# A recommender tower on one core: other issue of the x0 stores, folded layer sums, and a last tile on two engines

**Trace summary.** The page is one execution under the profiler, slowest core; times in us unless marked ns, Lnnn a source line. Parts: engine busy times, 40 slices in busy tenths (PEclk is TensorE's granted clock), DMA queues, the critical chain, the costliest instruction groups (busy, mean ns, idle before and its releaser), DMA issues.

```text
span 373.5 us, 4537 instructions
## 1 busy us (share of the span) xinstructions
PE 337.8 (90%) x1774; PEld 142.9 (38%) x1774; DVE 298.7 (80%) x169; ACT 106.6 (29%) x207; POOL 293.5 (79%) x159
## 2 busy tenths in 40 slices
PE   5776878998997699999997899999998999998996
PEld 5666622332321133533341234433422344332445
DVE  6961159889985999899959999899689988995810
ACT  0002224247005500561037002630291016405102
POOL 5777787779988999889988998898366954699740
PEclk9896999999999999999999999999999999999999
DMA  6796999999799999999799999997999999900000
GB/s 151 180 275 172 216 256 251 250 214 278 204 246 248 248 256 259 252 246 239 185 243 241 249 251 260 260 261 194 246 248 247 249 250 251 252 26 1 0 2 0
DMA packets 42009, 78.03 MB, mean 209 GB/s; under 512 B 16227, under 2 KB 24688, under 8 KB 41922
## 3 DMA queue, kind: packets, MB, share of 16 engines
q1 hardware_dynamic: 23962, 71.44, 77.6%
q10 hardware_dynamic: 14346, 5.36, 5.8%
q0 software_dynamic: 3680, 0.95, 2.2%
HBM read 75.56 MB, written 5.35 MB: 217 GB/s over the span
## 4 chain that ended last, share of the span: by engine, by line
PE 53%; POOL 19%; issue 8%; DMA 8%; DVE 7%; ACT 3%; SPq 1%; ACTq 0%; DVEq 0%
PE y_ps L658 43%; POOL emb L374 10%; POOL pz L397 9%; DMA ring<-x_dram 6%; DVE z L451 4%; PE m_ps L745 2%; PE m_ps L736 2%; ACT x_ps L521 2%; DMA emb<-in_tbl,idx 1%; DVE z L424 1%; ACT xdup L527 1%; DVE z L447 1%; PE x_ps L678 1%; PE m_ps L737 1%; PE t_ps L688 1%
## 5 line engine op out<-in xcount | busy, mean ns | idle before, releaser
L451 DVE TENSOR_TENSOR z<-x_ps,ring 128x2048 f32<-128x2048 f32 x83 | 184.2, 2280 | 4.2 <-PE y_ps L658 3.5
L397 POOL TENSOR_TENSOR pz<-xdup,ring 128x2048 f32<-128x2048 f32 x36 | 163.2, 4567 | 29.0 <-ACT xdup L527 21.3
L658 PE MATMUL y_ps<-z,wl 128*64 128x512 f32 x736 | 168.9, 595 | 12.1 <-DVE z L451 6.0
L374 POOL DMA_INDIRECT emb<-in_tbl,idx x115 | 129.4, 1125 | 36.5 <-issue 34.1
L658 PEld LDWEIGHTS y_ps<-z,wl 128*64 128x64 f32 x736 | 51.0, 137 | 115.9 <-issue 99.9
L424 DVE TENSOR_TENSOR z<-left,ring 128x2048 f32<-128x2048 f32 (+1 forms) x24 | 49.5, 2080 | 32.6 <-DMA ring<-x_dram 16.8
L658 PE MATMUL y_ps<-pz,wl 128*64 128x512 f32 x288 | 68.2, 594 | 1.8 <-POOL pz L397 1.7
L521 ACT ACTIVATE x_ps<-y_ps 64x512 f32<-64x512 f32 x64 | 36.5, 570 | 90.8 <-PE y_ps L658 90.0
L658 PE MATMUL y_ps<-z,w0s 128*64 128x512 f32 x160 | 36.9, 598 | 6.6 <-DVE z L424 6.6
L658 PEld LDWEIGHTS y_ps<-pz,wl 128*64 128x64 f32 x288 | 20.1, 137 | 44.4 <-issue 34.5
L527 ACT ACTIVATE xdup<-y_ps 64x512 f32<-64x512 f32 x60 | 35.5, 591 | 0.9
(11 more groups left out here) (59 smaller groups left out, 122.6 us busy)
## 6 DMA issues: line engine op xcount, KB each, us to landing
ring<-x_dram SPq DMA_DIRECT2D x122, 512.0 KB, 16.5
left<-x_dram SPq DMA_DIRECT2D x7, 512.0 KB, 13.2
x_dram<-x0t ACTq DMA_DIRECT2D x8, 256.0 KB, 3.3
emb<-in_tbl,idx POOLq DMA_INDIRECT x115, 7.6
w_h<-in_L_rec_W ACTq DMA_DIRECT2D x2, 512.0 KB, 12.5
wl<-w_h SPq DMA_DIRECT2D x4, 256.0 KB
wt<-in_W_top SPq DMA_DIRECT2D x2, 384.0 KB, 6.6
w_h<-in_L_rec_W ACTq DMA_DIRECT2D x2, 336.0 KB, 15.3
```

What stands on the lines that cost most here:

```text
L374: pool.indirect_dma_start(out=emb[:, tile % 2, DIM * t:DIM * (t + 1)], out_offset=None, in_=tables[t], in_offset=bass.IndirectOffsetOnAxis ...
L397: pool.tensor_tensor(out=pz[:, unit.index % PZR, :, :], in0=xdup[:, source.spread, None, :].broadcast_to([P, UNIT, PC]), in1=ring[:, slot, ...
L451: op = dve.tensor_tensor(out=z[:, unit.index % ZR, :, :], in0=x_ps[:, source.spread, None, :].broadcast_to([P, UNIT, PC]), in1=ring[:, slo ...
L658: op = pe.matmul(y_ps[HID * c:HID * (c + 1), bank, :], weights, products[:, CH * c:CH * (c + 1)], start=start, stop=stop)
```

**Starting point.**

| | before |
|---|---|
| time, median of 3 runs | 374.74 us (374.5 to 376.03) |
| time of the profiled execution | 375.35 us |
| span of its trace | 373.5 us |
| TensorE busy | 337.8 us (90%) |
| VectorE busy | 298.7 us (80%) |
| GpSimd busy | 293.5 us (79%) |
| ScalarE busy | 106.6 us (29%) |
| DMA traffic | 78.03 MB, mean 209 GB/s |
| matrix products of layers 1 and 2 that VectorE feeds | 736 rows, 168.9 us, 595 ns each |
| products of VectorE from the ring (2048 columns) | 83, 2280 ns each |
| products of GpSimd | 36, 4567 ns each |

**Task.**

```python
def _L0_rec_ref(embeddings, W0, W1, W2):
    x0 = embeddings                      # (512, 32, 16)
    xk = x0
    outs = []
    for W in (W0, W1, W2):               # (32, hk, 64)
        xk = jax.nn.relu(jnp.einsum('bmd,bhd,mhk->bkd', x0, xk, W))
        outs.append(jnp.sum(xk, axis=2))
    return jnp.concatenate(outs, axis=1)
e = jnp.stack([tbl_0[ids[:, 0]], ..., tbl_31[ids[:, 31]]], axis=1)
z = _L0_rec_ref(e, L0_rec_W0, L0_rec_W1, L0_rec_W2)
h = jnp.concatenate([z.reshape(z.shape[0], -1), dense_ctx], axis=1)     # (512, 208)
h = jnp.maximum(h @ W_top1 + b_top1, 0.0)                               # (512, 512)
h = jnp.maximum(h @ W_top2 + b_top2, 0.0)                               # (512, 256)
y = h @ W_top3
```

**Modification.**

- GpSimd, not ScalarE, issues the stores of x0 for tiles 1 to 3: tile 1 after the gathers of job (1, 0), tiles 2 and 3 behind the unit at position 3 of jobs (2, 2) and (2, 4). There are four stores to a tile where there were three, in runs of 2 KB where they had 512 bytes. To get the runs, TensorE transposes each tile by eight matrix products, each on every eighth column, where it made four transposes; for tiles 2 and 3 this stands before unit 1 of (2, p), not before unit 5.
- The two halves of `zin` are added before the first top layer: ScalarE moves one half to the other's partitions (`move`), VectorE adds (`fold`), and `mlp1` has 8 matrix products to a tile where it had 16.
- The last tile has top layers of its own: half of the first layer's products stand before the last unit of job (2, 7), the sum of layer 2 of pair 6 is taken earlier, that of pair 7 alone after the job, and ScalarE and VectorE share the activations of both hidden layers.

```diff
-TRANSPOSE_AT, DENSE_AT, MLP3_AT = 5, 4, 1
+TRANSPOSE_AT, DENSE_AT, MLP3_AT = {2: 1, 3: 1}, 4, 1
...
-        dense_t = sb("dense_t", [DENSE, P])
+        moved = sb("moved", [P, 2, P])
+        top = sb("top", [P, 2, P])
...
-        wt1 = sb("wt1", [P, 3, TOP1])
-        wt1d = sb("wt1d", [DENSE, TOP1])
+        wt1 = sb("wt1", [P, TOP1])
+        wt1e = sb("wt1e", [HID + DENSE, TOP1])
+        wt1l = sb("wt1l", [P, TOP1])
...
+        LAST_BANK = JOBS[2, PAIRS - 2].bank
+        last1_ps = (m_ps, y_ps[:, LAST_BANK, :].rearrange("p (q b) -> p q b", b=P))
+        last_zin = emb[:, 0, 0:P]
+        last2_ps = (t_ps[:, 0, :], x_ps[:, 0, 0:P])
...
-            sp.wait_ge(x0_stored, 16 * STORES)
+            sp.wait_ge(x0_stored, 16 * FIRST_STORES)
...
-                    sp.wait_ge(x0_stored, 16 * STORES * (p // 2 + 1))
+                    sp.wait_ge(next_stored, 16 * STORES * (p // 2))
...
+            def store_x0(tile):
+                pool.wait_ge(x0t_ready, tile + 1)
+                base, rest = tile * X0ROWS * ROW, X0ROWS - 2 * FIELDS
+                if tile == 0:
+                    for row in (0, FIELDS):
+                        pool.dma_start(bass.AP(x0_dram, base + row * ROW, [[P, P], [8 * ROW, 4], [1, P]]), x0t[:, :, :]).then_inc(next_stored, 16)
+                    pool.dma_start(bass.AP(x0_dram, base + 2 * FIELDS * ROW, [[P, rest * DIM], [1, P]]), x0t[0:rest * DIM, 0, :]).then_inc(next_stored, 16)
+                    return
+                for row in (0, FIELDS):
+                    pool.dma_start(bass.AP(x0_dram, base + row * ROW, [[CH, 2], [PC, 2 * FIELDS], [1, CH]]),
+                                  x0t.rearrange("p q b -> p (q b)")).then_inc(next_stored, 16)
+                for up in range(2):
+                    pool.dma_start(bass.AP(x0_dram, base + 2 * FIELDS * ROW + up * CH, [[PC, 2 * rest], [1, CH]]),
+                                  x0t[HID * up:HID * up + 2 * rest, :, :].rearrange("p q b -> p (q b)")).then_inc(next_stored, 16)
...
+                        if layer == 2 and p in (2, 4) and unit.pos == POOL_AT[layer, p][0]:
+                            store_x0(p // 2 + 1)
...
+                    if (layer, p) == (1, 0):
+                        store_x0(1)
...
+            def fold(n, part):
+                if part == 0:
+                    dve.wait_ge(moved_ready, 3 * n - 1)
+                    dve.wait_ge(zin_ready, 3 * n - 1)
+                    if n > 1:
+                        dve.wait_ge(h1_mm, n - 1)
+                    dve.tensor_tensor(out=top[0:HID, 0, :], in0=zin[0:HID, 0, :], in1=moved[0:HID, 0, :], op=ALU.add)
+                    dve.tensor_tensor(out=top[HID:P, 0, :], in0=zin[HID:P, 1, :], in1=moved[HID:P, 0, :], op=ALU.add).then_inc(top_ready, 1)
+                else:
+                    dve.wait_ge(moved_ready, 3 * n)
+                    dve.wait_ge(zin_ready, 3 * n)
+                    dve.tensor_tensor(out=top[0:HID, 1, :], in0=zin[0:HID, 2, :], in1=moved[0:HID, 1, :], op=ALU.add).then_inc(top_ready, 1)
+            def last_sum(part, p):
+                dve.wait_ge(xs_ready, JOBS[2, p].number + 1)
+                dve.wait_ge(h1_mm, TILES - 1)
+                dve.tensor_reduce(out=last_zin if part else zin[:, 2, :], in_=xs[:, ODD if part else 2, :].rearrange("p (d b) -> p b d", b=P),
+                                  op=ALU.add, axis=AX.X).then_inc(zin_ready, 1)
+            def last_top1():
+                dve.wait_ge(last1_mm, 2)
+                for m in range(2):
+                    dve.tensor_scalar(out=h1[:, 2 + m, :], in0=last1_ps[1][:, m, :], scalar1=bt1[:, 2 + m:3 + m], scalar2=0.0,
+                                      op0=ALU.add, op1=ALU.max).then_inc(last1_ready[1], 1)
+            def last_top2():
+                dve.wait_ge(last2_mm, 2)
+                dve.tensor_scalar(out=h2[:, 1, :], in0=last2_ps[1], scalar1=bt2[:, 1:2], scalar2=0.0,
+                                  op0=ALU.add, op1=ALU.max).then_inc(last2_ready[1], 1)
...
-                layer_units(1, p, hooks={3: [(2, p - 1)]} if p > 0 else {})
+                layer_units(1, p, hooks={3: lambda: sums(2, p - 1), 4: lambda: fold(p // 2, 0), 6: lambda: fold(p // 2, 1)} if p > 0 and p % 2 == 0 else {})
                 l0(p + 1)
-                layer_units(2, p, hooks={2: [(1, p)], 5: [(0, p + 1)]})
+                layer_units(2, p, hooks={2: lambda: sums(1, p), 5: lambda: sums(0, p + 1)})
             p = PAIRS - 2
-            layer_units(1, p, hooks={3: [(2, p - 1)]})
+            layer_units(1, p, hooks={3: lambda: sums(2, p - 1), 4: lambda: fold(p // 2, 0)})
+            fold(p // 2, 1)
             l0(p + 1)
-            layer_units(2, p, 0, LATE, hooks={2: [(1, p)]})
-            layer_units(1, p + 1, hooks={2: [(0, p + 1)]})
+            layer_units(2, p, 0, LATE)
+            layer_units(1, p + 1, hooks={2: lambda: sums(0, p + 1)})
             layer_units(2, p, LATE, UNITS)
-            layer_units(2, p + 1, hooks={1: [(1, p + 1)], 2: [(2, p)]})
-            sums(2, p + 1)
+            layer_units(2, p + 1, hooks={1: lambda: sums(1, p + 1), 2: lambda: last_sum(0, p), 3: lambda: fold(TILES, 0), 4: lambda: fold(TILES, 1)})
+            last_sum(1, p + 1)
+            last_top1()
+            last_top2()
...
             def copy_x0(tile):
                 act.wait_ge(x0_transposed, tile + 1)
-                act.wait_ge(x0_stored, 16 * STORES * tile)
+                act.wait_ge(x0_stored, 16 * FIRST_STORES)
+                if tile > 1:
+                    act.wait_ge(next_stored, 16 * STORES * (tile - 1))
                 act.activation(x0t[:, :, :], t_ps[:, :, :], ACT.Copy).then_inc(x0t_ready, 1)
+            def move(n, layer):
+                act.wait_ge(zin_ready, 3 * (n - 1) + layer + 1)
+                if layer == 0 and n > 1:
+                    act.wait_ge(top_ready, 2 * (n - 1))
+                to, from_ = (slice(HID, P), slice(0, HID)) if layer == 1 else (slice(0, HID), slice(HID, P))
+                act.activation(moved[to, layer // 2, :], zin[from_, layer, :], ACT.Copy).then_inc(moved_ready, 1)
...
+            def last_top1():
+                act.wait_ge(last1_mm, 1)
+                for m in range(2):
+                    act.activation(h1[:, m, :], last1_ps[0][:, m, :], ACT.Relu, bias=bt1[:, m:m + 1]).then_inc(last1_ready[0], 1)
+            def last_top2():
+                act.wait_ge(last2_mm, 1)
+                act.activation(h2[:, 0, :], last2_ps[0], ACT.Relu, bias=bt2[:, 0:1]).then_inc(last2_ready[0], 1)
...
-                    store_x0(1)
...
-                    store_x0(t + 1)
                 evac(2, p)
                 if p % 2 == 0:
                     dense(t)
+                    move(t + 1, 0)
+                else:
+                    move(t + 1, 1)
+                    move(t + 1, 2)
...
+            move(TILES, 0)
+            move(TILES, 1)
+            move(TILES, 2)
             evac(2, p + 1)
-            top1(TILES)
-            top2(TILES)
+            last_top1()
+            last_top2()
             top3(TILES)
...
+                if tile > 0:
+                    for n in range(DIM // 2):
+                        d = 4 * (n % 2) + n // 2
+                        op = pe.matmul(t_ps[HID * (d // 4):HID * (d // 4 + 1), d % 4, :], emb[:, tile % 2, d:FIELDS * DIM:DIM // 2], ident[:, :],
+                                       start=True, stop=True)
+                    op.then_inc(x0_transposed, 1)
+                    return
...
-            def mlp1_begin(n):
-                pe.wait_ge(y_copied, n - 1)
-                pe.wait_ge(zin_ready, 3 * n - 1)
+            def last_mlp1_begin(half):
+                pe.wait_ge(y_copied, TILES - 1)
+                pe.wait_ge(dense_ready, TILES)
+                pe.wait_ge(top_ready, 2 * TILES)
+                for m in (2 * half, 2 * half + 1):
+                    cols, to = slice(P * m, P * (m + 1)), last1_ps[m // 2][:, m % 2, :]
+                    pe.matmul(to, wt1[:, cols], top[:, 0, :], start=m % 2 == 0, stop=False, skip_group_check=True)
+                    pe.matmul(to, wt1e[:, cols], top[0:HID + DENSE, 1, :], start=False, stop=False, skip_group_check=True)
+            def last_mlp1_end():
+                pe.wait_ge(zin_ready, 3 * TILES + 1)
+                for m in range(M1):
+                    op = pe.matmul(last1_ps[m // 2][:, m % 2, :], wt1l[:, P * m:P * (m + 1)], last_zin,
+                                   start=False, stop=True, skip_group_check=True)
+                    if m % 2 == 1:
+                        op.then_inc(last1_mm, 1)
+            def last_mlp2():
+                for n, t in enumerate((0, 2, 1, 3)):
+                    pe.wait_ge(last1_ready[t // 2], t % 2 + 1)
+                    for m in range(M2):
+                        op = pe.matmul(last2_ps[m], wt2[:, t, P * m:P * (m + 1)], h1[:, t, :], start=n == 0, stop=n == M1 - 1, skip_group_check=True)
+                        if n == M1 - 1:
```

(94 more changed lines are left out.)

**Outcome.** New time over old: 1.047, so slower.

The changed kernel takes 393.28 us (median of 4 runs, 390.61 to 394.8) where the kernel before took 375.38 us beside it (374.5 to 376.03): a ratio of 1.047, 95% interval 1.041 to 1.053. It is slower by 17.9 us. The profiled executions have spans of 393.0 and 373.5 us.

A forecast was written before the change was run, and what follows sets the result against it. TensorE was taken to bound the kernel from about 156 us. Tail 2.8, first top layer 3.2, transposes -1, stores -1.5, longer runs +0.5: 4 us off, 370.7 us; likeliest 370.3, range 366.0 to 375.0.

The forecast's parts named there:

- small additions: VectorE in the first top layer: additions bring it close to its limit, so two tiles keep about 70%; no separate price.
- GpSimd's issue: Stores of tile 2, before GpSimd's unit at position 6 of (2, 2): 0.94 us each, 4 us; TensorE loses about 1.5.
- 0.5 us back for the longer runs: DMA transfers of the x0 stores: longer runs give back about 0.5 us.
- 1 us in all for being wider: Four wider transposes a tile on TensorE: 0.6 us each tile, of which 1 us shows.
- The rival that was named: Issuing a 128-run store costs GpSimd 4 us; (2, 2) and pair 3 wait some 10, time 379; slower overall: chance 0.11.
- The tail: After job (2, 7): first activation 2.7 us sooner, shared activations 1.1 more, four earlier products cost about 1; net gain 2.8.
- The first top layer: Half of its TensorE products saved: 2.3 us off for each of three tiles, of which 3.2 us in all is kept.
- the first of the three: Tile 0, in pair 2: the saving of 2.3 us is lost because TensorE then waits for GpSimd.
- the second tile: One of the two tiles after tile 0, expected to keep about 70% of 2.3 us; 3.2 us for both.
- the forecast's first two terms: Net gain at the tail, 2.8 us, and gain in the first top layer, 3.2 us.

**Why the prediction was wrong.**

The forecast was 370.3 us, within 366.0 to 375.0, and the kernel takes 393.28 us: the direction was wrong. The cause is two costs that were priced at almost nothing: VectorE's additions of the folded sums, and the new form of the stores together with the transposes moved for it. With stores and transposes put back as they were, the kernel took 384.69 us, and with the additions made cheap as well, 372.94 us, no slower than the kernel before (375.6 us beside it). A job, below, is one layer of one pair: (2, 4) is layer 2 of pair 4.

- **The main cause, first half: VectorE's additions of the folded sums.** The forecast called them small additions and gave them no price. An addition of 64 x 128 takes 0.27 us alone, but in job (1, 6) two took 2.29 and 4.52 us while GpSimd multiplied, and each ended when a product of GpSimd ended. That job takes 23.8 to 25.1 us in every kernel that adds from SBUF, and 18.5 us before the change and in both kernels where the moved half lies in PSUM, so that only one operand comes from SBUF; there the additions take 0.26 to 0.29 us. In the kernel with the old stores and transposes this one edit took the time from 384.69 to 372.94 us. About half of that is (1, 6); the rest lies in jobs without an addition. In the kernel with the new stores cut in two and the transposes late, (1, 6) fell as much (24.2 to 18.5 us), but other jobs rose, and the whole gained between 0.7 us (the profiled executions) and 8.0 us (the medians, 392.08 to 384.10). The 83 products for which VectorE reads one operand from PSUM took 2.27 to 2.30 us each in the changed kernel, whatever GpSimd did. The Trainium skill, "SBUF — State Buffer", section "Who interferes with whom", says that a VectorE instruction with two SBUF inputs contends with a GpSimd instruction that reads SBUF, that the shared port pair is an exclusive lock, and that the order of issue decides which of the two is blocked; the trace agrees, with 0.27 us alone and 4.52 us beside a product that takes 4.54.
- **The main cause, second half: the new form of the stores, with the transposes moved because of it.** Putting stores and transposes back as they were took the kernel from 393.28 to 384.69 us. The forecast priced the stores by GpSimd's issue, four at 0.94 us each, and gave the transfers 0.5 us back for the longer runs. The issue was priced high enough (0.87 us for a large store, 0.54 for a small one). The landing was not looked at: the loads of the next tile started 13.9 us after the copy into `x0t` (4.9 before the change), with the DMA engines busy 21%. Neither the queue nor the length of the runs is to blame: GpSimd issuing the old stores cost only about 2 us (377.27 us, ratio 1.007), and runs of 2 KB landed in 2.6 us once each store was cut in two, so that its first dimension counted 64 and not 2. The packets show why: of the 128 packets of 4096 bytes that tile 3's large stores move, mostly two were under way at a time, never more than six, over 10.1 us; with the stores cut they passed within 2.8 us, for most of it 12 or more at a time. The Trainium skill, "DMA: Bandwidth & Descriptors", section "Why a DMA increments its semaphore by 16 and not by 1", says that a DMA takes the largest number of engines up to 16 that divides the slowest dimension of both its sides, here 2 for a whole store and 16 for a cut one; the counts of packets agree.
- **The early transposes.** The forecast gave the transposes 1 us in all for being wider, and nothing for where they stand. In the changed kernel they make its largest single loss: job (2, 4) takes 21.91 us where it took 9.68. TensorE waited 9.15 us for gathers of tile 3 that had not landed, the last of them issued 11.4 us later than before the change, and the granted clock was halved (1.2 GHz) when it went on, so that 16 rows took 5.60 us and not 3.60. This is also why quick stores alone gave so little, 390.62 us: the wait was 10.0 us there. But with the transposes alone put back the kernel took 400.72 us, for then the slow stores came later. With slow stores they save more than they cost. With the stores cut and the transposes late, (2, 4) took 13.8 us, but job (1, 3) took 25.5 where it had 20.4, and the kernel 387.65 to 392.08 us by the executions counted: no clear gain.
- **The rival that was named**, an issue of 4 us for each store on GpSimd, did not occur. The side it stood for, slower, did, through the landing: that the outcome was on that side is no credit to its mechanism.
- **What was right.** The tail: from the last job to the end 7.6 us where it was 11.45, against which the last job takes 1.6 us more, so 2.2 us net where 2.8 was forecast. The first top layer: 3.0 us off the job that holds it for each of three tiles, where 2.3 was forecast. That the first of the three would be lost to a wait for GpSimd came out too: with the old stores and cheap additions job (0, 3) takes 3.0 us less and (2, 2), right behind it, 2.6 us more. For the second tile the same happened against the forecast ((2, 4) 2.6 us more), so that kernel gained 2.6 us by the medians (372.94 to 375.6) and not the 6.0 of the forecast's first two terms.

These costs do not add up to a fixed account: each figure holds for the kernel that it was measured in, and the kernel with old stores and cheap additions is not clearly faster than the kernel before (0.977 to 1.003), whose own runs beside it spread from 373.67 to 382.59 us.

What stays open: with the stores cut in two, the transposes late and the additions cheap, the kernel took 384.10 us, still 1.8% above the kernel before. TensorE waits there 19.3 us for GpSimd's products, and 1.7 us before the change. GpSimd holding the stores between its products and gathers is the likely reason, but it was not tested by itself in that kernel. In the kernel before, with GpSimd as the issuer alone changed, that wait rose to 10.6 us, yet the whole lost only about 2 us.

**What to carry to other kernels.**

Price a small instruction by what its operands' memory shares with its neighbours, not by its size: two SBUF operands on VectorE beside a busy GpSimd made 0.27 us into 4.52, and moving one operand to PSUM ended it. Look at the first dimension of a store's two sides before its run length, for longer runs over a first dimension of 2 landed much later than short ones over 128. Ask also of each time saved which engine comes next: 3.0 us saved on TensorE were lost again where GpSimd was late. And when an engine has no slack, a step that is moved earlier needs its inputs earlier too: check when the last gather lands before placing what reads it.

**What the runs showed that was not expected.**

- A store of the slow form holds its issuer when that is ScalarE: the two stores of 8 KB behind the large ones took 13.17 and 15.05 us to issue in the two kernels that have it so, while GpSimd issued the same two in 1.07 us. Job (1, 0), behind them, took 40.6 and 44.0 us there and 29.2 with GpSimd. With the issuer alone changed the kernel took 400.08 us and not 393.28.
- Two stores of 128 KB were quicker than one of 256 KB with the same bytes and runs: from the copy to the next loads it took 5.6 us, not 13.9.
- VectorE's products from `left` and the ring, both in SBUF, can be held in the same way: one of 128 x 1024 takes 1.23 us as a rule, and 4.77 us in the kernel with only the folded sums and the new last tile, where it fell beside a product of GpSimd. Before the change one of 128 x 2048 already took 5.00 us where the median is 2.28, so the collision was there to be seen.
